# One megakernel on one core: gate logits in eight 64x32 matmul tiles, a matching spread of the second norm's factors, and another order of TensorE's work

## The diff under test

The logits of a unit were eight matmuls of 128 x 32 weights, two for each group of 32 output partitions. Now each reads 64 partitions (one half of the pixels) with a 64 x 32 weight tile, and the two halves go to two PSUM banks, so that each of the eight has its own tile of the array. ACT's copy gathers from both banks. The order of the logits in `lg` changes with it: an L or E job now covers one piece of 1024 contiguous columns, its spread uses a new constant `spread2` (128 x 1024) that is built at the start, and top_values waits for one such job and not for two. The pixel numbers of the candidates need two more small DVE instructions per image. The ring of pieces has 5 places, not 6.

In PE's step the spread of position 2 moves behind conv1 of the next step; the sums of x1, of its squares and of xc's squares are shared out between the place ahead of conv2 and the place behind the logits, and x sums and norm_bias stand in a new order. DVE takes the spread of position 2 behind top_values and the rstd. The expert stage's first matmul waits for the last copy of logits.

```diff
@@ -33,7 +33,7 @@
 SCATTERS = tuple((b, g) for b0 in (0, 3) for g in range(2) for b in range(b0, b0 + 3)) + ((6, 0), (7, 0), (6, 1), (7, 1))
 PIECES = 4
 PIECE = HW // 2 // PIECES
-RING = 6
+RING = 5
 CAND = PIECES * K
 MRG = 2 * CAND + PIECES
 SQC = 3
...
@@ -123,6 +120,7 @@
         ident = sb("ident", [P, P])
         stat_w = sb("stat_w", [P, 8, 32])
         spread = sb("spread", [P, 16 * 64], F32R)
+        spread2 = sb("spread2", [P, PIECES * 2 * P], F32R)
         second = sb("second", [P, 1])
         gsel = sb("gsel", [P, P])
         w1bd = sb("w1bd", [P, P])
...
@@ -187,10 +185,10 @@
         ew2 = xs[0][:, 0:NE * 2 * C].rearrange("p (e k o) -> p e k o", e=NE, k=2)
         eb2 = gbd[0:NE, :]
         eq = xs[0][:, HW // 2:HW].rearrange("p (b f i) -> p b f i", b=NB, f=GATHERS)
-        late = lg[:, 2 * PIECE:4 * PIECE]
+        late = lg[:, 2 * PIECE:3 * PIECE]
         pool_f = late[0:C + 1, 0:NE * NB + 3 * NB]
-        zsq = [eq[:, 6:8].rearrange("p b f i -> p (b f i)"), late[:, CH:2 * CH]]
-        diags = [eq[:, 7 - p % 2].rearrange("p f i -> p (f i)") for p in range(3)] + [late[:, 2 * CH:3 * CH]]
+        zsq = [eq[:, 6:8].rearrange("p b f i -> p (b f i)"), sqx[:, 0:CH]]
+        diags = [eq[:, 7 - p % 2].rearrange("p f i -> p (f i)") for p in range(3)] + [late[:, CH:2 * CH]]
         hg = us[1][:, 0:4 * CH]
         ht = us[1][:, 4 * CH:5 * CH]
         eot = us[1][:, 5 * CH:7 * CH]
...
@@ -202,6 +200,7 @@
         bc, cv = banks("bc", 2), banks("cv", 2)
         tl, st1, st2 = banks("tl", 2), banks("st1"), banks("st2")
         lgp, pt = tl[:, 0:CH], tl[:, CH:2 * CH]
+        lg_banks = (lgp, pt)
         first_banks = [bc, cv]
         bc_of = [bc[:, 0:CH], bc[:, CH:2 * CH]]
         pc, pd = cv[:, 0:CH], cv[:, CH:2 * CH]
...
@@ -246,7 +245,7 @@
         x_h = x.rearrange("b c (h m n) -> b h c m n", h=HALVES, m=NG)
         out_ts = [o.rearrange("(h u p t) c -> u p h (t c)", h=HALVES, u=NU, p=P) for o in outs]
 
-        RSTD_STEPS, GN_STEPS, LN2_STEPS, TOP_STEPS, MRG_STEPS = 4, 7, 5, 11, 11
+        RSTD_STEPS, GN_STEPS, LN2_STEPS, TOP_STEPS, MRG_STEPS = 4, 7, 5, 13, 11
 
         def unit(buf, u, ring=NU):
             j = u % ring
...
@@ -256,7 +255,6 @@
 
             return buf[C * h:C * h + C, UN * u + CH * sl:UN * u + CH * sl + CH]
 
-        bc_l = bc[:].rearrange("p (sl i r) -> p i sl r", sl=2, i=2)
 
         def place(b, i):
...
@@ -397,9 +395,9 @@
                 for sl in range(2):
                     for sub in range(2):
                         for h in range(2):
-                            c, col = 2 * sub + h, UN * u + CH * sl + SUB * sub
-                            mm = pe.matmul(lgp[NE * c:NE * c + NE, SUB * sl:SUB * sl + SUB], gcen[:, NE * h:NE * h + NE],
-                                           xs[par][:, col:col + SUB], start=True, stop=True)
+                            c, col, r = 2 * sl + sub, UN * u + CH * sl + SUB * sub, slice(C * h, C * h + C)
+                            mm = pe.matmul(lg_banks[h][NE * c:NE * c + NE, 0:SUB], gcen[r, NE * h:NE * h + NE],
+                                           xs[par][r, col:col + SUB], start=True, stop=True)
                 mm.then_inc(e_done, 1)
 
             def x1_sums(b, par, m):
...
@@ -434,6 +432,9 @@
 
             def xc_square_sums(n, m):
                 pe.wait_ge(sqc_done, NU * n + 2 * m + 2)
+                if m == 1 and n > 0:
+
+                    pe.wait_ge(mean_ready, mean_count(n, 4))
                 sum_group(st1[:, SUB:2 * SUB], sqc, m, SQC, n == 0).then_inc(sumsq_done, 1)
 
             def spread_at(it, at):
...
@@ -473,15 +474,18 @@
                     pe.matmul(mrg_p, fold[:].rearrange("p g e -> p (g e)"), cnd4[:].rearrange("p r c -> p (r c)"),
                               start=True, stop=True).then_inc(bc_filled, 1)
                     return
+                if kind in ("L", "E"):
+                    for h in range(2):
+                        for w in range(2):
+                            r, col = slice(C * w, C * w + C), P * (2 * k + h)
+                            mm = pe.matmul(bc[:, CH * w + SUB * h:CH * w + SUB * h + SUB], spread2[r, col:col + P], rstd2_s[r, :],
+                                           start=True, stop=True)
+                    mm.then_inc(bc_filled, 1)
+                    return
                 for i in range(2):
                     for sl in range(2):
-                        if kind in ("L", "E"):
-                            u = L_UNITS[k] + 2 * i
-                            c, w = 2 * (u % 2) + sl, 4 * C * (u // 2)
-                            weights, stat = spread[32 * c:32 * c + 32, w:w + 4 * C:2], rstd2_s
-                        else:
-                            c, w = 2 * (k % 2) + sl, 2 * C * (2 * (k // 2) + i)
-                            weights, stat = spread[32 * c:32 * c + 32, w:w + 2 * C], mean_s if kind == "C" else rstd_s
+                        c, w = 2 * (k % 2) + sl, 2 * C * (2 * (k // 2) + i)
+                        weights, stat = spread[32 * c:32 * c + 32, w:w + 2 * C], mean_s if kind == "C" else rstd_s
                         mm = pe.matmul(out[:, CH * sl + SUB * i:CH * sl + SUB * i + SUB], weights,
                                        stat[32 * c:32 * c + 32, :], start=True, stop=True)
                 mm.then_inc(bc_filled, 1)
...
@@ -505,48 +509,47 @@
                 b, u = (it, s - 1) if s else (it - 1, NU - 1)
                 if conv:
                     conv1(it, par, s)
+                if s:
+                    spread_at(it, (s - 1, 2))
                 if b >= 0:
                     tokens(b, b % 2, u)
                 if s == NU - 1 and p1:
                     norm_sums(n)
+
+                if s == 0 and b >= 0:
+                    x1_sums(b, b % 2, NG - 1)
+                if s in (1, 2, 3) and p1:
+                    xc_square_sums(n, s - 1)
+                if s in (4, 6):
+                    x1_sums(it, par, s // 2 - 1)
                 if s != 4:
                     spread_at(it, (s, 0))
-
-                if s == 0 and b >= 0:
-                    x1_sums(b, b % 2, NG - 1)
-                    x1_square_sums(b, NG - 1)
-                if s == 1 and p1:
-                    xc_square_sums(n, 0)
-                if s == 2 and p1:
-                    xc_square_sums(n, 1)
-                if s in (2, 4, 6):
-                    x1_sums(it, par, s // 2 - 1)
-                if s in (3, 5, 7):
-                    x1_square_sums(it, (s - 3) // 2)
-                if s == 3 and p1:
-                    xc_square_sums(n, 2)
                 if conv:
                     conv2(it, s)
                 if not p1 and s in PAIR_AT:
                     spread_pixels(PAIR_AT.index(s))
-                if s == 4:
-                    spread_at(it, (s, 0))
-                else:
-                    spread_at(it, (s, 1))
+                spread_at(it, (s, 0 if s == 4 else 1))
                 if b >= 0:
                     logits(b, b % 2, u)
+                if s == NU - 1 and p1:
+                    norm_bias(n)
+
+                if s == 3 and p1:
+                    xc_square_sums(n, 3)
+                if s == 0 and b >= 0:
+                    x1_square_sums(b, NG - 1)
+                if s == 2:
+                    x1_sums(it, par, 0)
+                if s in (3, 5, 7):
+                    x1_square_sums(it, (s - 3) // 2)
+                if s in (0, 1) and p1:
+                    x_sums(n, s + 2)
+                if s in (4, 6) and n + 1 < NB:
+                    x_sums(n + 1, s // 2 - 2)
                 if s == 4:
                     spread_at(it, (s, 1))
-                if s == NU - 1 and p1:
-                    norm_bias(n)
-
-                if s in (0, 1) and p1:
-                    x_sums(n, s + 2)
-                if s == 3 and p1:
-                    xc_square_sums(n, 3)
-                if s in (4, 6) and n + 1 < NB:
-                    x_sums(n + 1, s // 2 - 2)
-                spread_at(it, (s, 2))
+                if s == NU - 1:
+                    spread_at(it, (s, 2))
 
             def prologue():
...
@@ -600,7 +603,7 @@
                 pe.wait_ge(pooled_ready, p + 1)
                 if p == 0:
                     pe.wait_ge(ebias_ready, 1)
-                    pe.wait_ge(tok_done, NU * NB)
+                    pe.wait_ge(lcopy_done, NU * NB)
                 for e in range(NE):
                     grp, slot = e // 4, e % 4
                     mm = pe.matmul(h_banks[grp // 2][32 * slot:32 * slot + 32, HID * (grp % 2):HID * (grp % 2) + HID],
...
@@ -712,7 +715,8 @@
 
                     act.wait_ge(expl_done, i - RING + 1)
                 col = place(b, u // 2) + CH * (u % 2)
-                nc.scalar.activation(lg[:, col:col + CH], lgp, ACT.Copy).then_inc(lcopy_done, 1)
+                nc.scalar.activation(lg[:, col:col + CH].rearrange("p (h r) -> p h r", h=2),
```

(32 more changed lines are left out.)

## The program it belongs to

```python
x = x + conv_block(ln_c(x))     # conv_block(v) = v + w2 @ relu(w1 @ gn(v) + b1) + b2
t = to_tokens(x)                # 8 x 16384 tokens x 64 channels
# expert block on ln_t(t): (v - mean) / sqrt(var + eps) over the 64 channels
logits = einsum('bsd,ed->bse', ln_t(t), gate_w) + gate_b
probs = softmax(logits, axis=1)             # over the pixels of an image
vals, idx = top_k(probs.transpose(0, 2, 1), 8)
pooled = sum_k vals * gathered rows         # per expert
out_e = expert_mlp(pooled)                  # gelu MLP, 64 -> 256 -> 64
t = t + scatter_add(idx, vals * out_e)
```

## Where the time went without the edit

| what | value |
|---|---|
| time, median of 3 runs | 657.46 us (654.98 to 659.8) |
| span of the profiled execution | 654.4 us |
| PE busy | 545.2 us (83%) |
| DVE busy | 488.4 us (75%) |
| ACT busy | 428.7 us (66%) |
| POOL busy | 186.8 us (29%) |
| chain of work that ended last | PE 42%, DVE 30%, ACT 13%, issue 12% |

### Profiler output for the unedited kernel

The page is one execution under the profiler, slowest core; times in us unless marked ns, Lnnn a source line. Parts: engine busy times, 40 slices in busy tenths (PEclk is TensorE's granted clock), DMA queues, the critical chain, the costliest instruction groups (busy, mean ns, idle before and its releaser), DMA issues.

```text
span 654.4 us, 14326 instructions
## 1 busy us (share of the span) xinstructions
PE 545.2 (83%) x5838; PEld 281.5 (43%) x5838; DVE 488.4 (75%) x955; ACT 428.7 (66%) x603; POOL 186.8 (29%) x110
## 2 busy tenths in 40 slices
PE   3569989998989898989898989898979887576983
PEld 1234444443444344434443444344434333346663
DVE  5675565889888978897889788978887778695211
ACT  2455778678967896789678967896879556361100
POOL 1008262206120712071207120712062441101332
PEclk9956999999999999999999999999989989975575
DMA  8950246433643364436443644364111554300000
GB/s 197 199 125 32 80 135 169 135 112 107 171 129 115 109 171 125 120 109 169 122 121 109 175 115 125 109 176 109 67 65 66 178 156 143 103 2 6 11 15 8
DMA packets 26753, 73.40 MB, mean 112 GB/s; under 512 B 4152, under 2 KB 4152, under 8 KB 22592
## 3 DMA queue, kind: packets, MB, share of 16 engines
q1 hardware_dynamic: 25664, 71.44, 39.7%
q0 software_dynamic: 1024, 1.05, 0.6%
HBM read 38.40 MB, written 34.08 MB: 111 GB/s over the span
## 4 chain that ended last, share of the span: by engine, by line
PE 42%; DVE 30%; ACT 13%; issue 12%; DMA 2%; POOL 0%; SPq 0%; ACTq 0%; DVEq 0%; POOLq 0%
PE st L364 10%; ACT junk L740 7%; DVE xs L881 7%; PE cv L375 6%; PE cv L383 6%; PE tl L392 5%; PE bc L485 5%; DVE us L871 5%; DVE lg L869 3%; PE cv L626 2%; DVE top_i L968 2%; ACT tok L705 2%; DVE us L873 2%; PE tl L401 2%; ACT hid L700 2%
## 5 line engine op out<-in xcount | busy, mean ns | idle before, releaser
L1285 POOL TENSOR_TENSOR xs<-xs,us 128x1024 f32<-128x1024 f32 x64 | 151.2, 2379 | 365.1 <-DVE xs L881 173.1
L881 DVE SCALAR_TENSOR_TENSOR xs<-cv,vecs,xs 128x1024 f32<-128x1024 f32 x64 | 82.1, 1282 | 48.4 <-PE cv L383 48.3
L733 ACT ACTIVATE sqc<-us 128x1024 f32<-128x1024 f32 x64 | 67.5, 1055 | 44.1 <-DVE us L871 43.3
L700 ACT ACTIVATE hid<-cv,b1n 128x1024 f32<-128x1024 f32 x64 | 71.2, 1113 | 37.2 <-PE cv L375 36.7
L871 DVE TENSOR_TENSOR us<-xs,bc 128x1024 f32<-128x1024 f32 x60 | 73.0, 1216 | 19.3 <-PE bc L485 18.9
L392 PEld LDWEIGHTS tl<-ident,xs 128*128 128x128 f32 x512 | 63.8, 195 | 53.6 <-issue 53.5
L364 PE MATMUL st<-xs,stat_w 128*32 128x256 f32 x1024 | 73.7, 409 | 10.5 <-DMA xs<-in_x 9.0
L740 ACT ACTIVATE junk<-us 128x1024 bf16<-128x1024 f32 x64 | 67.3, 1051 | 22.8 <-DVE gsum L873 22.1
L873 DVE CUSTOM_DVE_ANT_0 us<-us,bc 128x1024 f32<-128x1024 f32 x60 | 72.9, 1215 | 11.2 <-PE bc L485 9.9
L485 PE MATMUL bc<-rstd_s,spread 32*128 32x256 f32 x368 | 47.6, 336 | 36.3 <-DVE gsum L873 20.3
L392 PE MATMUL tl<-ident,xs 128*128 128x128 f32 x512 | 76.3, 294 | 0.8 <-ACT lg L715 0.8
(11 more groups left out here) (184 smaller groups left out, 661.7 us busy)
## 6 DMA issues: line engine op xcount, KB each, us to landing
xs<-in_x SPq DMA_DIRECT2D x64, 512.0 KB, 7.0
out_rows<-tok SPq DMA_DIRECT2D x64, 512.0 KB
us<-in_e_w SPq DMA_DIRECT2D x8, 260.0 KB
xs<-in_e_w SPq DMA_DIRECT2D x8, 256.0 KB
sqc<-out_rows,idx_all POOLq DMA_INDIRECT x16
out_rows<-sqc,idx_all POOLq DMA_INDIRECT x16, 2.1
vecs<-in_b SPq DMA_DIRECT2D x4, 0.2 KB, 13.7
gate_bias<-in_gate_b SPq DMA_DIRECT2D x4, 0.1 KB, 12.0
```

The costliest lines, as they stand in the source:

```text
L700: nc.scalar.activation(hid[:], cv[:], ACT.Relu, bias=b1n[:, par:par + 1]).then_inc(h_done, 1)
L881: nc.vector.scalar_tensor_tensor(out=xu, in0=cv[:], scalar=vecs[:, 3:4], in1=xu, op0=ALU.add, op1=ALU.add).then_inc(x1_done, 1)
L1285: nc.gpsimd.tensor_tensor(xu, xu, su, ALU.add).then_inc(s_done, 1)
```

## Forecast, written ahead of the run

PE was taken as tightest in a 65 us iteration, with DVE tighter after the change; 657.5 us less 26 for about 7.5 iterations at 3.5 us, plus 3 for the constant, gave 634.5 us, range 621 to 649.

## Timing with the edit

| | before | after |
|---|---|---|
| time, median of 10 executions each | 656.85 us | 696.56 us |
| span of the profiled execution | 654.4 us | 692.9 us |
| mean granted clock of PE | 0.917 | 0.876 |
| PE / DVE / ACT busy | 545.2 / 488.4 / 428.7 us | 553.1 / 496.6 / 424.9 us |

What follows compares the result with a forecast made beforehand.

Steps and rivals of the forecast that it cites:

- Square sums of about 0.9 us stood ahead of conv2 while DVE waited 1.22 us for it; they move behind: PE's step: moving these sums behind conv2 was to help make up for what DVE withholds; no size of its own.
- what DVE withholds: Iteration: with PE at 54.7 us and DVE about 56.6, DVE is tighter and keeps much of the gain; the order makes up.
- the tiles' gain: Logits in the iteration: eight 64 x 32 tiles take half of PE's time, 3.6 us less an iteration.
- the later square sums hold up the second norm and ACT's copies: Slower end, with tiles no faster: each iteration grows 1 us, 668 us; chance 0.05 for slower by over 1%.
- the 3.5 us an iteration: Iteration falls from 65 to 61.5 us; the tiles alone can give all; 26 us over about 7.5 iterations.
- the sum: Whole kernel: 657.5 us, less 26 for the iterations, plus 3 for the constant, gives 634.5 us.
- The logits: PE, start of logits to next group: 0.89 us halves to 0.45 us, 3.6 us less an iteration.
- PE is tightest: Iteration of 65 us: PE busy 58.3 us, DVE 56.2, ACT 51.6, so PE was taken as the tightest engine.
- the same wait may come back: PE's 1.13 us wait before the third spread, to be filled by conv1, may return ahead of the tokens; no size.
- The constant at the start: Start of kernel: 32 small instructions that build the new constant may cost 3 us.

## Afterwards

### Why the prediction was wrong

The forecast was 634.5 us, in a range of 621 to 649 us, with 0.85 for faster. The measured time is 696.56 us against 656.85 us, slower by 5.9%.

**The main cause** is where the new order of PE's work put the sums of x1's squares, the statistics for the second norm: behind the logits of steps 3, 5, 7 and 0, and no longer ahead of conv2. ACT squares x1 into a ring of two units and must wait for those sums before it can square on; it waited 0.8 us in all for them before and 53.6 us after, and its copies, the logarithm and exponential of the first norm and the relu stand behind that wait in ACT's fixed order. With these sums alone put back ahead of conv2 in the changed kernel it took 660.7 us, so they account for 35.9 of the 39.7 us. With PE's new order put alone into the kernel before it took 682.4 us, and with that order and the sums put back 660.7 us: 21.7 us without the tiles. The 14 us between 35.9 and 21.7 need the late sums together with the tiles and DVE's later use of the third spread. An estimate from the marks of the iterations: with the order alone an iteration without a drop of the clock grew by 3.1 to 3.5 us, some 20 us in six; the changed kernel's six grew by 32.7 us, which leaves some 13 us. Its six held 51 us of granted clock 0.5, the kernel before 3.4 us, so the clock is the likely carrier, which was not isolated.

**The step that failed** was the claim that the new order of PE's work gains, in the words "Square sums of about 0.9 us stood ahead of conv2 while DVE waited 1.22 us for it; they move behind". It was counted as a gain, because the row showed whom the sums held up. It did not ask who waits for the sums: the order was to make up for what DVE withholds of the tiles' gain, and put alone into the kernel before it cost 3 to 4% (a ratio of 1.0325; medians of 655.7 and 682.4 us). The forecast did name "the later square sums hold up the second norm and ACT's copies" as its way to a slower end, but priced it at 1 us an iteration and joined it to tiles that work no faster; the iteration grew by 5.4 us while the tiles did work faster.

**PE's clock was left out, and with it the tiles' gain.** The forecast let the tiles alone give all of the 3.5 us an iteration. The granted clock was at 1.00 in the iterations before, but for one drop of 3.4 us, and the sum held it there. After the change it fell to 0.5 once an iteration, in five of six near a stop of PE of 2.2 us. With the tiles alone, in the old order, a stop behind the logits grew from 1.19 to 1.60 us, the clock fell in every iteration and the kernel took 678.7 us (655.7 before); with half of those logits matmuls issued twice, to no use, that stop was 1.20 us again, the first four iterations had no drop and took 65.0 to 65.6 us, as before, and the kernel took 664.6 us. The Trainium skill says in "TensorE: Matmul & The Clock Gate", Part 1, that the array's clock is gated by how busy PE has lately been and that the idle state passes half of the pulses. The rows agree as to the two levels: the same group of sums took 1.07 and 1.93 us.

**The logits** were priced at half, 0.45 us, less 3.6 us an iteration. They measure 0.59 us from start to start, 2.4 us less an iteration. The direction was right, the size was two thirds. The Trainium skill lists 64x32 as eight tiles under "TensorEngine Tiling (Array Packing)", Available Configurations, and gives under Theoretical Speedup up to 2 for a dimension of 64 or less; the trace here shows 1.5.

**The gain itself was counted on the wrong side.** "PE is tightest" was read from 58.3 us of busy time in 65. But PE and DVE go by turns: one pair of PSUM banks `bc`, filled by PE with a spread and used by DVE, 21 times an iteration. With the squares ahead again PE is busy 342.4 us in six iterations and not 351.2, and an iteration without a drop still takes 66.0 us, while DVE's wait for conv2 and its wait for spreads merely change places (48.3 and 28.8 us before, 9.7 and 64.8 us then). The third spread was moved behind conv1 to fill PE's stops; PE's idle time ahead of spreads went only from 56.0 to 55.5 us with the whole change, and to 46.1 us with the squares ahead again. The warning in the forecast that "the same wait may come back" was right; the 3.5 us an iteration should have followed it. That this loop of turns sets the 65 us is argued from these waits; no run gave the kernel a second `bc`, and why the iteration is some 0.8 us longer than the 65.0 to 65.3 us before, and not equal, stays open.

**The constant at the start** was to cost 3 us. DVE has 4.7 us more work in the first 45 us (33.60 against 28.95), but the first mark of the iterations comes at 48.5 us and not at 48.8: it cost nothing, as DVE had idle time there.

### What to carry to other kernels

Before work is moved later on an engine, look up every semaphore it raises and who waits for it, above all the engine that refills its input ring: a ring of two leaves the engine that fills it little slack, and here a later sum became its delay. A busy share does not say that an engine is the limit; where two engines hand one buffer to and fro, less work on one of them can turn into its wait, so look for the wait on the far side of the saving first. And on PE a longer wait can have a second price, the clock, so the granted clock belongs in the forecast of any change that makes PE stop for longer.

### What the runs showed of the hardware that was not expected

The length of a stop alone does not tell whether the clock falls behind it. In the kernel before, stops of PE of 1.1 to 1.2 us, two an iteration, left the granted clock at 1.00 through six iterations, and the one drop, at 481 us, came behind stops of 0.90 and 1.83 us. With the tiles and the new order but the squares ahead of conv2, one stop of 1.2 us in each iteration had a drop within 4 us behind it in three of six. With the tiles alone in the old order it fell within 2 us behind five of six stops of 1.60 us. With the new order alone it fell within 2 us behind one of five stops of 1.84 us. The low clock lasted 3.4 to 13.6 us each time. What decides was not found.

Matmuls issued twice, to no use, made the kernel with the tiles alone 14 us faster (678.7 to 664.6 us) by that alone.

Eight fp32 matmuls of 256 columns over eight 64x32 tiles took 0.59 us, over four 128x32 column tiles 0.89 us: a gain of 1.5, not 2.
